# Layer 0 of a graph network: messages added to four partial sums in DRAM by accumulating indirect DMAs

## What was changed

`by_src`, the ranks, the padding and the first sum go. Four partial sums of all nodes (`partial`) lie in DRAM, zeroed in the setup by four DMAs. `add_by_source` takes four tiles at a time. For each tile VectorE compares each edge's src with all 128 of the tile (`same`), builds the weighted one-hot of the local dst (`ohw`) and finds the edges that have an earlier one of equal src; TensorE multiplies `ohw` by `same` into `join`, ScalarE copies that from PSUM, and the matmul with `table` gives each edge the sum of all messages of its src in the tile. GpSimd adds the rows to the tile's partial sum by an indirect DMA that accumulates: the first edge of each src to its node's row, all others to spare rows that nobody reads. Tile i of each four goes to partial sum i, and a DMA waits for the one before it on the same partial sum to have landed. `collect` loads the four partial sums and adds them to `X`.

```diff
+G0 = 4
+NG0 = 10
+T0 = G0 * NG0
+ITER0 = ET // T0
+R0 = 5
+ROWS = NTP * NP
+SPARE = NT * NP
...
-    by_src = dram("by_src", [ET * P, MW])
+    src_seq = dram("src_seq", [ET * P])
+    partial = dram("partial", [G0 * ROWS, D])
...
+                        k(g.affine_select(out=tri[:, :], in_=ones[:, :], pattern=[[-1, P]], compare_op=ALU.is_gt,
+                                          fill=0.0, base=0, channel_multiplier=1))
+                        k(g.iota(spare[:, :], [[ROWS, G0]], base=SPARE, channel_multiplier=1, **exact))
...
+                        k(g.memset(acc[:, :, :], 0.0))
...
-                        g.memset(acc[:, :, :], 0.0).then_inc(s_acc, 1)
-
-                        pool.wait_ge(s_pads, 1)
-                        for i in range(2 * NT):
-                            g.indirect_dma_start(by_src, bass.IndirectOffsetOnAxis(ap=pads[:, i:i + 1], axis=0), zero[:, :], None,
-                                                 bounds_check=ET * P - 1, oob_is_err=False).then_inc(s_padded, 16)
-
                         pool.wait_ge(s_off, 1)
                         pool.wait_ge(s_rows, 16)
                         for i in range(4):
                             g.indirect_dma_start(blocks[:, i, :], None, edges,
                                                  bass.IndirectOffsetOnAxis(ap=block_of[:, i:i + 1], axis=0)).then_inc(s_blk, 16)
-                        pool.wait_ge(s_padded, 16 * 2 * NT)
+                        pool.wait_ge(s_blk, 64)
...
+                        for k in range(G0):
+                            sp.dma_start(partial[k * ROWS:(k + 1) * ROWS, :].rearrange("(t p) f -> p t f", p=NP), acc[:, :, 0:D]
+                                         ).then_inc(s_zero, 16)
+                        for k, seq, at in ((0, dst_seq, P), (1, ldst_seq, 0), (2, src_seq, 0)):
                             sp.wait_ge(s_trc, k + 1)
                             for i in range(4):
                                 sp.dma_start(seq[at + i * q * P:at + (i + 1) * q * P].rearrange("(p e) -> p e", e=P),
                                              seqt[:, k, i, :]).then_inc(s_seq, 16)
...
-                        go(v.memset(rank[:, :], 0.0))
-
-                        for f, b in ((srcf, bins), (dstf, bind)):
...
+                        v.tensor_scalar(rows[:, :, 3], srcf[:, :], float(N - 1), None, ALU.min).then_inc(s_fill, 1)
                         n0 = go.n
                         with dve.Fori(0, NT) as b:
 
-                            at = b * 6 + n0
-                            tile = iota_f[:, bass.ds(b, 1)]
-                            v.tensor_scalar(eq[:, :], bins[:, :], tile, None, ALU.is_equal).then_inc(s_ch, 1)
-                            v.tensor_scalar(tmp2[:, :], bind[:, :], tile, 0.0, ALU.is_equal, ALU.add,
+                            v.tensor_scalar(tmp2[:, :], bind[:, :], iota_f[:, bass.ds(b, 1)], 0.0, ALU.is_equal, ALU.add,
                                             accum_out=cnt[:, 1, bass.ds(b, 1)]).then_inc(s_ch, 1)
-                            dve.wait_ge(s_ch, at + 2)
-                            v.tensor_tensor_scan(cum[:, :], one[:, :], eq[:, :], 0.0, ALU.mult, ALU.add).then_inc(s_ch, 1)
-                            dve.wait_ge(s_ch, at + 3)
-                            v.tensor_copy(cnt[:, 0, bass.ds(b, 1)], cum[:, EC - 1:EC]).then_inc(s_ch, 1)
-                            v.tensor_tensor(tmp[:, :], eq[:, :], cum[:, :], ALU.mult).then_inc(s_ch, 1)
-                            dve.wait_ge(s_ch, at + 5)
-                            v.tensor_tensor(rank[:, :], rank[:, :], tmp[:, :], ALU.add).then_inc(s_ch, 1)
-                            dve.wait_ge(s_ch, at + 6)
-                        go.n = n0 + NT * 6
+                            dve.wait_ge(s_ch, b + (n0 + 1))
+                        go.n = n0 + NT
...
-                        n1 = go.n
-                        with dve.Fori(0, NT) as b:
-                            v.tensor_scalar(tmp[:, :], bins[:, :], iota_f[:, bass.ds(b, 1)], first[:, bass.ds(b, 1)],
-                                            ALU.is_equal, ALU.mult).then_inc(s_ch, 1)
-                            dve.wait_ge(s_ch, b * 2 + (n1 + 1))
-                            v.tensor_tensor(rank[:, :], rank[:, :], tmp[:, :], ALU.add).then_inc(s_ch, 1)
-                            dve.wait_ge(s_ch, b * 2 + (n1 + 2))
-                        go.n = n1 + 2 * NT
-                        v.tensor_copy(rows[:, :, 3], rank[:, :]).then_inc(s_fill, 1)
...
+                        go(v.tensor_scalar(work[:, :], meta[:, :, 3], spare[:, 0:1], None, ALU.subtract))
+                        go(v.tensor_tensor(srcd[:, :], work[:, :], owned[:, :], ALU.mult))
+                        v.tensor_scalar(srcq[:, :], srcd[:, :], spare[:, 0:1], None, ALU.add).then_inc(s_ready, 1)
+                        dve.wait_ge(s_ready, 2)
+                        for k in range(3):
...
+        def owners(eng, own, it, q, hi, n=G, of=T):
+            eng.reg_load(regs[eng.engine][0:n], own[0:1, bass.ds(it * of + q * n, n)])
+            return [eng.snap(r, min_val=0, max_val=hi) for r in regs[eng.engine][0:n]]
+        def add_by_source():
 
             with ExitStack() as c:
+                bs = sb(c, "bs", [P, R0, G0 * P])
+                same = sb(c, "same", [P, 2, G0, P])
+                prior = sb(c, "prior", [P, G0, P])
+                oh = sb(c, "a_oh", [P, G0, P])
+                ohw = sb(c, "ohw", [P, 2, G0, P])
+                join = sb(c, "join", [P, 2, G0 * P])
+                msg = sb(c, "msg", [P, R0, G0, D])
+                idx = sb(c, "idx", [P, R0, G0], I32)
+                earlier = sb(c, "earlier", [P, G0])
+                where = sb(c, "where", [P, G0])
+                pJ = [ps(c, f"pJ{s}", [P, 512]) for s in range(2)]
                 pE = [ps(c, f"pE{s}", [P, 512]) for s in range(2)]
+                bs_in = [sem(c, f"as_bs_in{q}") for q in range(R0)]
+                landed = [sem(c, f"as_landed{k}") for k in range(G0)]
+                (same_made, prior_made, counted, chosen, idx_made, oh_made, ohw_made, joined, join_made, expanded, messaged,
+                 begun) = (sem(c, "as_" + n) for n in
+                           "same_made prior_made counted chosen idx_made oh_made ohw_made joined join_made expanded messaged begun".split())
+                first = 0
                 with nc.Block() as block:
                     @block.sync
                     def _(sp):
+                        with sp.Fori(0, ITER0) as it:
+                            for q in range(NG0):
+                                sp.wait_ge(same_made, it * NG0 + (q + 1))
+                                sp.dma_start(bs[:, q % R0, :], src_seq[bass.ds((it * NG0 + q) * (G0 * P), G0 * P)]
+                                             .partition_broadcast(P)).then_inc(bs_in[q % R0], 16)
 
                     @block.vector
                     def _(dve):
                         v = nc.vector
+                        dve.sem_inc(same_made, R0)
+                        def prepare(it):
+                            for q in range(NG0):
+                                at = bass.ds((it * NG0 + q) * G0, G0)
+                                wide = [P, G0, P]
+                                dve.wait_ge(bs_in[q % R0], it * 32 + (16 * (q // R0) + 16))
+                                dve.wait_ge(joined, it * NG0 + (q + 1))
+                                v.tensor_tensor(same[:, q % 2, :, :], bs[:, q % R0, :].rearrange("p (g e) -> p g e", g=G0),
+                                                srcq[:, at].unsqueeze(2).to_broadcast(wide), ALU.is_equal).then_inc(same_made, 1)
+                                v.tensor_tensor(oh[:, :, :], iota_f[:, :].unsqueeze(1).to_broadcast(wide),
+                                                ldst[:, at].unsqueeze(2).to_broadcast(wide), ALU.is_equal).then_inc(oh_made, 1)
+                                dve.wait_ge(same_made, it * NG0 + (R0 + q + 1))
+                                v.tensor_tensor(prior[:, :, :], same[:, q % 2, :, :], tri[:, :].unsqueeze(1).to_broadcast(wide),
+                                                ALU.mult).then_inc(prior_made, 1)
+                                dve.wait_ge(oh_made, it * NG0 + (q + 1))
+                                v.tensor_tensor(ohw[:, q % 2, :, :], oh[:, :, :],
+                                                meta[:, at, 2].unsqueeze(2).to_broadcast(wide), ALU.mult).then_inc(ohw_made, 1)
+                                dve.wait_ge(prior_made, it * NG0 + (q + 1))
+                                v.tensor_reduce(earlier[:, :], prior[:, :, :], AX.X, ALU.add).then_inc(counted, 1)
+                                dve.wait_ge(counted, it * NG0 + (q + 1))
+                                v.scalar_tensor_tensor(out=where[:, :], in0=earlier[:, :], scalar=0.0, in1=srcd[:, at],
+                                                       op0=ALU.is_equal, op1=ALU.mult).then_inc(chosen, 1)
```

(227 more changed lines are left out.)

15 lines of the change are left out of this document (3 added, 12 removed).

## The program it belongs to

```python
def _L0_gnn_ref(x, weight, edge_row, edge_col, edge_val):
    support = x @ weight
    gathered = edge_val[:, None] * support[edge_col]
    return jax.ops.segment_sum(gathered, edge_row, num_segments=N_NODES)

h = jnp.maximum(_layernorm(x, axis=-1), 0.0)
x = x + _L0_gnn_ref(h, L0_gnn_weight, src, dst, edge_weight)     # this change
h = jnp.maximum(_layernorm(x, axis=-1), 0.0)
x = x + _L1_gnn_ref(h, L1_gnn_weight, src, dst, edge_type_8, edge_weight)
# two attention layers follow: h from x, x = x + layer(h)
```

## Baseline

| | |
|---|---|
| time, median of 3 | 4921.79 us (4920.21 to 4922.71) |
| the profiled execution's own time | 4923.45 us |
| its span in the profile | 4921.7 us |
| GpSimd (POOL) busy | 2689.2 us (55%) |
| TensorE (PE) busy | 2647.8 us (54%) |
| VectorE (DVE) busy | 2282.6 us (46%) |
| ScalarE (ACT) busy | 722.3 us (15%) |
| median time from issue to landing of a scatter to `by_src` | 2.5 us |

### Its profile

How to read it: one execution, slowest core, us unless ns; L and a number is a source line. 1 busy time by engine, 2 the same in 40 slices (tenths; PEclk the granted TensorE clock), 3 DMA queues, 4 the chain that set the end, 5 groups by cost and what they waited for, 6 DMA issues and landing times. The chain is left out here.

```text
span 4921.7 us, 47809 instructions
## 1 busy us (share of the span) xinstructions
PE 2647.8 (54%) x8062; PEld 1806.3 (37%) x8063; DVE 2282.6 (46%) x4807; ACT 722.3 (15%) x1677; POOL 2689.2 (55%) x2716
## 2 busy tenths in 40 slices
PE   2147676565756665755550566656554343066664
PEld 1024343344334443444440344435443333044433
DVE  4711111455445555355555566665511111566666
ACT  2023333565300000100000000004420000000000
POOL 0357777000067775377770777760047776077775
PEclk9565666899877676877675667677765555567666
DMA  1034443555433332455543333330022221333333
GB/s 37 31 114 150 151 151 134 166 172 152 197 117 104 104 105 80 130 160 161 161 150 47 99 101 101 101 99 2 4 75 60 60 60 42 53 100 101 101 101 95
DMA packets 286037, 507.99 MB, mean 103 GB/s; under 512 B 72343, under 2 KB 177483, under 8 KB 282418
## 3 DMA queue, kind: packets, MB, share of 16 engines
q0 software_dynamic: 122592, 293.06, 20.2%
q1 hardware_dynamic: 147026, 205.46, 13.8%
q10 hardware_dynamic: 16384, 9.12, 1.1%
HBM read 398.51 MB, written 115.64 MB: 104 GB/s over the span
## 5 line engine op out<-in xcount | busy, mean ns | idle before, releaser
L1179 POOL DMA_INDIRECT c3rows<-s_table,c3idx x440 | 420.9, 956 | 377.5 <-DVE c3idx L1230 243.6
L1023 POOL DMA_INDIRECT g2msg<-value_table,g2idx x440 | 455.8, 1036 | 258.2 <-DVE g2idx L1131 124.4
L1023 POOL DMA_INDIRECT g3msg<-wh_table,g3idx x440 | 454.8, 1034 | 254.4 <-DVE g3idx L1131 120.5
L1023 POOL DMA_INDIRECT g1msg<-rel_table,g1idx x440 | 418.8, 952 | 254.6 <-DVE g1idx L1131 120.8
L1179 POOL DMA_INDIRECT c2rows<-key_table,c2idx x440 | 419.8, 954 | 221.5 <-issue 127.4
L965 POOL DMA_INDIRECT by_src<-msg,idx x440 | 429.6, 976 | 142.1 <-issue 130.3
L1074 PE MATMUL g2pM<-g2msg,g2oh 128*128 128x264 f32 x880 | 373.3, 596 | 220.3 <-DVE acc L1102 212.1
L1074 PE MATMUL g3pM<-g3msg,g3oh 128*128 128x264 f32 x880 | 373.3, 595 | 218.8 <-DVE acc L1102 207.9
L935 PE MATMUL pE<-table,oht 128*128 x880 | 395.1, 590 | 163.9 <-ACT msg L948 147.6
L1074 PE MATMUL g1pM<-g1msg,g1oh 128*128 128x256 f32 x880 | 338.3, 557 | 230.5 <-DMA g1msg<-rel_table,g1idx 159.8
L1074 PEld LDWEIGHTS g2pM<-g2msg,g2oh 128*128 128x128 f32 x880 | 240.0, 291 | 345.9 <-DVE acc L1102 270.6
(11 more groups left out here) (336 smaller groups left out, 3792.1 us busy)
## 6 DMA issues: line engine op xcount, KB each, us to landing
g0msg<-by_src SPq DMA_DIRECT2D x88, 660.0 KB, 4.2
bl<-ldst_seq SPq DMA_DIRECT2D x88, 320.0 KB, 3.7
c2bl<-ldst_seq SPq DMA_DIRECT2D x88, 320.0 KB, 4.7
c3bl<-ldst_seq SPq DMA_DIRECT2D x88, 320.0 KB, 4.1
rel_table<-ry SPq DMA_DIRECT2D x26, 1024.0 KB, 3.8
by_src<-msg,idx POOLq DMA_INDIRECT x440, 2.5
g1msg<-rel_table,g1idx POOLq DMA_INDIRECT x440, 2.7
c2rows<-key_table,c2idx POOLq DMA_INDIRECT x440, 2.7
```

Of the source, the lines that this page charges most:

```text
L1023: nc.gpsimd.indirect_dma_start(msg[:, q, i, 0:D], None, table_of, bass.IndirectOffsetOnAxis(ap=idx[:, q, i:i + 1], axis=0)).then_inc(fille ...
L1179: nc.gpsimd.indirect_dma_start(rows[:, q, i, :], None, table_of, bass.IndirectOffsetOnAxis(ap=idx[:, q, i:i + 1], axis=0)).then_inc(gather ...
```

## Measured

New time over old: 0.972, so faster.

| | before | after |
|---|---|---|
| time, median | 4922.17 us | 4785.15 us |
| span of the profiled execution | 4921.7 us | 4779.3 us |
| DMA engines busy, 320 to 760 us | 0.46 | 0.75 |
| median from issue to landing of a message scatter | 2.5 us | 4.5 us |

The ratio of times is 0.972 (95% interval 0.9701 to 0.9739): faster by 2.8%, where 6.5% was forecast. Of the four executions after, three took 4781.36, 4781.99 and 4788.30 us; the fourth took 5494.96 us and is left out of the ratio, though it counts in the median, which is 4781.99 us without it. 4785.15 us lies 5 us above the range's end of 4780 us, and 4781.99 us lies 2 us above it.

A forecast was written before the change was run, and what follows sets the result against it. The prediction took GpSimd's issuing to bound the old by-source copy and TensorE, up to 6.3 us a group, the new loop; 4922 - 366 - 110 + 55 + 97 = 4598 us, predicted as 4600 us, range 4480 to 4780.

The forecast's parts named there:

- the loop's term: Main loop, 110 groups of four tiles: 6.0 us a group taken, 660 us in all, +97 us.
- The removed first sum: After the last scatter: the sum that reads the by-source copy back goes whole, 366 us saved.
- the collecting of four partial sums in its place: After the loop: four loads about 55 us, last add 7 us, less the 7 us add that goes: +55 us.
- The setup, 110 us earlier: Setup: ranks and 50 padding scatters go, the gather of blocks moves from 266 to near 146 us; ends 110 us earlier.
- a third sequence and the zeroing: Setup: a third sequence and the tail of the zeroing give back about 10 us of the saving.
- the old sum: Whole kernel: 4922 - 366 - 110 + 55 + 97 = 4598 us.
- TensorE as the likeliest bound: Main loop: TensorE's products 5.4 us a group plus some 0.9 us waiting for ScalarE's copy, 6.3 us; less at higher clock.
- The danger named for the slower side: Main loop: accumulating DMAs needing 10 us or more to land make it 1100 us, kernel 5040 us; chance of slower 0.07.
- a variant of 6.7 us a group: Main loop: GpSimd's scatters take 1.38 us beside a busy VectorE, plus 0.30 us: 6.7 us a group, kernel about 4675 us.

## Afterwards

### Why the direction was right and the size wrong

The main cause of the outcome: the kernel got faster since the pass that read the messages back in their new order (312 us, net of what collecting costs) and the sorting in the setup (116 us) went, and it got less fast than forecast since adding to DRAM by an accumulating indirect DMA costs GpSimd 1.54 us to issue where a plain one of the same 128 rows costs 0.96 us. GpSimd's issue bounds the loop, and 440 of them make it 847 us long. With plain writes in place of the adds the kernel took 4524.0 us instead of 4785.15 us, and the loop 600 us. The step of the prediction that failed is the loop's term: GpSimd at the plain price, and TensorE as the bound.

Point by point, with what the prediction had said:

- **The removed first sum, and the collecting of four partial sums in its place: -311 us forecast.** The forecast took 366 us away and added 55 us for four loads. From the last scatter to the next stage's statistics 373.8 us became 62.2 us, -311.6 us. The removal is right; that the other term fits as well is partly luck. The first load was issued at 1048.7 us, 11.3 us after the start of the last scatter, and the forecast had no term for that; the fourth add began 40.3 us after that issue, where four loads were put at 55 us. The adds came 9.4 us apart: loads and adds overlap, so only the last add of 6.83 us stands alone.
- **The setup, 110 us earlier.** Right in mechanism, and nearly in size: the gather of blocks was forecast near 146 us and came at 148.19 us, held by TensorE's projection and the few counts behind it and no longer by ranks and padding. The first scatter came 115.5 us earlier: of the 10 us put down for a third sequence and the zeroing, only 2 us came (gather to first scatter 39.8 us before, 42.2 us after).
- **The loop, 6.0 us a group and +97 us. Here the sum failed.** GpSimd was put at 4 x 1.28 = 5.1 us a group, with the price of a plain scatter's issue (976 ns) for the accumulating one. It measured four times 1.54 and 0.30 us, which is 7.4 us, and 0.3 us more for the DMAs that take longer: 7.7 us a group, +285 us. Put into the old sum, 4922 - 366 - 110 + 55 + 285 gives 4786 us, the measured time.
- **TensorE as the likeliest bound, up to 6.3 us a group.** It never was. Its products kept it busy for 5.2 us a group (296.2 us from 320 to 760 us, for 57 groups), near the 5.4 us forecast, inside the 7.7 us that GpSimd takes. With plain writes a group took 5.5 us, neither the 6.3 us nor the 6.0 us taken, and GpSimd was the bound again: 1.06 us an issue in the mean and 0.31 us between them. TensorE's granted clock was 0.93 there and 0.64 in the changed kernel (320 to 760 us), both means between its levels of 1.2 and 2.4 GHz, and one of the two products of a tile's expansion had a mean of 447 ns against 627 ns. The prediction had priced TensorE by the stage before, at a granted clock of 0.65.
- **The danger named for the slower side, landings of 10 us or more.** The median landing took 4.5 us, and a group leaves 7.7 us for it. With eight partial sums, where each DMA waits for one two groups back, the loop took 848 us, unchanged. The danger did not come; the price sat ahead of the landing, in the issue.

What makes the issue dearer is only in part known. Halving each row's bytes took the DMA engines' busy share from 0.76 to 0.51 and left the issue at 1543 ns, and the first DMA of the loop, with nothing of the loop in the queue ahead of it, already took 1.64 us and the second 1.57 us: it isn't back-pressure of the DMA engines. It isn't mainly work for each row: with 64 rows instead of 128 the issue took only 0.14 us less. A rival that no run isolates is the number of packets, 144 for each accumulating DMA, 80 with half of the rows and 48 for a plain one (the software queue's packets from 320 us on, divided by the scatters). Between the two accumulating sizes, 64 packets fewer went with 0.14 us; by that rate, an estimate, the 96 packets between 144 and 48 make 0.21 of the 0.58 us. The rest stays open.

Of the contention with VectorE, which the prediction gave as a variant of 6.7 us a group, a small part is real: one of the four DMAs of a group took 1.96 us in place of 1.54 us. By the mean of 1624 ns against the median of 1543 ns this is 36 us over 440 DMAs. No run took VectorE's work away, so that it is VectorE that stretches them is read from the coincidence in the trace alone: from 300 to 1000 us, of 362 DMAs, all 85 of 1.8 us or more ran beside three or more of VectorE's operations, and all 163 with none beside them took 1.54 us. Not every overlap stretches one, as 84 beside the first two wide operations of a group took 1.54 us too.

The Trainium skill, page DMA: Bandwidth & Descriptors, section SWDGE vs HWDGE vs iDMA, says that accumulation during a DMA is for GpSimd's software path only. The kernel issues its adds there and the trace has no other path to compare. The same page, section Anatomy of one DMA, calls the generation of descriptors small and variable within a fixed cost near 2 us, most of which is completion. The trace does not show what GpSimd does within an issue; here the issue occupies it for 1.54 us of each DMA, against a median of 4.5 us to landing, and that is what bounds the loop. The measurement decides.

### What to carry to other kernels

Price a new kind of DMA at its issue, too, and not only at its landing or its bytes: in a loop bounded by GpSimd's issuing, an accumulating scatter of 128 rows cost 1.54 + 0.30 us where a plain one cost 0.96 + 0.30 us, and narrower rows or more partial sums changed the loop by about 1% at most. The exchange still paid, since the dearer loop (+285 us) replaced a whole reading stage (-312 us net of collecting) and the sorting in the setup (-116 us). Where most of the price is per instruction, fewer and fuller DMAs are what to look for; no run here tried that.

### What the runs showed of the hardware

- An accumulating DMA of full 1 KB rows also loads the DMA engines far more than a plain one. The software queue (packets, MB, share of 16 engines), first of the changed kernel from 320 to 860 us with 280 scatters, then with plain writes from 320 to 760 us with 321 scatters, then with half of the rows from 320 to 760 us with 253 scatters:

```profile
q0 software_dynamic: 40226, 36.64, 64.0%
```

```profile
q0 software_dynamic: 15408, 42.09, 25.6%
```

```profile
q0 software_dynamic: 20196, 16.56, 34.3%
```

  64.0% x 540 x 16 / 280 gives 19.7 us of engine time for each accumulating DMA, and 25.6% x 440 x 16 / 321 gives 5.6 us for each plain one. The bytes of one are the same, 0.13 MB, but they go in 144 packets instead of 48.
- The issue time depended little on the number of rows (1543 ns for 128, 1401 ns for 64) and its median not on their length (1543 ns for half).
- TensorE's granted clock was higher where the loop gave it more products, at the same busy share. The windows of 500 to 600 us (us, then PE, PEld, DVE, ACT, POOL busy, clock, DMA share, GB/s), first of the changed kernel, then with plain writes:

```profile
500.00:600.00 100.00, 65.96 (x208) 43.34 (x206) 44.47 (x91) 27.73 (x65) 84.14 (x53) 0.65 0.76 101
```

```profile
500.00:600.00 100.00, 66.54 (x294) 43.21 (x292) 63.47 (x129) 39.51 (x94) 77.75 (x74) 0.95 0.43 144
```

About 66 us busy in both, but 208 products against 294: at a granted clock of 0.65 the engine spent the same time on fewer products. Both clocks are means between the levels of 1.2 and 2.4 GHz. No run isolates what made the clock rise. So a busy share of 66% was no sign that TensorE was near its bound.
